# Extra constant products on TensorE between the pieces of a twelve-block decoder, with the order of the pieces on every engine laid out anew

### What is the reference?

```python
x = x + _L0_attn_ref(_layernorm(x, axis=-1), L0_attn_W_qkva, L0_attn_gamma)
x = x + _L0_xattn_ref(_layernorm(x, axis=-1), ctx_1024, ...)
x = x + _L0_ffn_ref(_layernorm(x, axis=-1), ...)
x = x + _L1_attn_ref(_layernorm(x, axis=-1), ...)
x = x + _L1_xattn_ref(_layernorm(x, axis=-1), ctx_1024, ctx_1024, ...)
x = x + _L1_ffn_ref(_layernorm(x, axis=-1), L1_ffn_weight)
x = x + _L2_attn_ref(_layernorm(x, axis=-1), ...)
x = x + _L2_xattn_ref(_layernorm(x, axis=-1), ctx_1024, mask_BxS2_ik0, ...)
x = x + _L2_ffn_ref(_layernorm(x, axis=-1), ...)
x = x + _L3_attn_ref(_layernorm(x, axis=-1), ...)
x = x + _L3_xattn_ref(_layernorm(x, axis=-1), ctx_1024, ctx_1024, mask_BxS2_ik1, ...)
x = x + _L3_ffn_ref(_layernorm(x, axis=-1), ...)
return x
```

### What was edited?

`keep_warm` puts extra products on TensorE's list ahead of chosen pieces. Each multiplies the constant matrices `centre` and `ident` (128x128 by 128x128, fp32) into the first 128 columns of a PSUM bank; nothing reads the result. `WARM` lists 215 positions in threes: how many pieces after the last one, how many products, and from which stream's banks. 188 of the positions have products, 752 in all. Every block has a string `SPARE` with one character for each of its TensorE pieces, that names a bank of its stream in which nothing is held at that point. The extra products wait for nothing and signal nothing. The strings of `RUNS` are replaced for all five engines; the pieces and their number are the same, their interleaving is another. The `SPARE` strings of most classes and the strings of `RUNS` and `WARM` are cut here.

```diff
 class Sub:
...
+    SPARE = ""
+
     def __init__(self, core, prev, s, turn):
...
 class L1Attn(Sub):
...
+    SPARE = "333333333333---3-12220--1--3--3311"
+
     STEPS = 16
...
 class L2Ffn(Sub):
...
+    SPARE = "333322--33--3--3--3--3--3--3--2"
+
     TILES = 3
...
 RUNS = dict(
-    sp="111121451121451121451122111111",
-    pe="212311414122424151114122314221124241114111412212111123241222229111111112111112111223213121225251121217111111"
...
+    sp="111121453245324511222112",
+    pe="2123114141224241515121314121124341515111121112122226132222e1121211122512113181111212713812122611212131121214"
...
-    act="2131241231227131112111124231312111311211642122512312113231112111112f112113423611t113912333411111122132313341"
...
+    act="213124123122713131112121113221721212313421227112113311227e1133116423412412x133431421215112312111412221131135"
...
-    dve="21321121147413d14312613231133231c11161521112212343615313111121111111111111111111111111111121111b121211151311122"
...
+    dve="21321121147413h31162631361112111c2317221234511a15113211121112111211121112111211121112111211121a1111321111232"
...
-    pool="11431222431222431222332211")
+    pool="1155225411125522431211")
+
+WARM = ("711270z00z00q20z00o10220h603d02b11d12b12d1731v112c11a1121410140f20120130120320e10770l20d20130210d41941830810"
...
-def alternate(streams, runs):
+def alternate(streams, runs, between=None):
 
+    done = [0, 0]
     for n, run in enumerate(runs.replace("\n", "")):
         for _ in range(int(run, 36)):
+            if between:
+                between(done)
             next(streams[n % 2])
+            done[n % 2] += 1
     for program in streams:
         assert next(program, None) is None
 
 
+def keep_warm(eng, k, spare):
+
+
+    places = [[int(d, 36) for d in WARM[j:j + 3]] for j in range(0, len(WARM), 3)]
+    ahead = itertools.accumulate(p[0] for p in places)
+    at = {n: p[1:] for n, p in zip(ahead, places) if p[1]}
+
+    def between(done):
+        number, s = at.get(sum(done), (0, 0))
+        for _ in range(number):
+            bank = k.psum[s][int(spare[s][done[s]])]
+            eng.matmul(bank[:, 0:128], k.const("centre"), k.const("ident"), start=True, stop=True)
+
+    return between
+
+
...
-        both = lambda eng, name, program: alternate([stream(eng, s, program) for s in S], RUNS[name])
+        both = lambda eng, name, program, between=None: alternate([stream(eng, s, program) for s in S], RUNS[name], between)
+        spare = ["".join(u.SPARE for u in jobs[s]) for s in S]
...
             @block.tensor
             def _(eng):
-                both(eng, "pe", lambda u: u.pe_program(eng))
+                both(eng, "pe", lambda u: u.pe_program(eng), keep_warm(eng, k, spare))
```

More of the change, by code:

```diff
@@ L1 @@
+import itertools
 from contextlib import ExitStack
@@ L324 @@
 class L0Attn(Sub):
+    SPARE = "3333-"
     SPLIT = 2.0 ** -56
@@ L441 @@
 class L0Xattn(Sub):
+    SPARE = "3333---1---333311--30---30---30330001-333333311--30---30---303"
     HEADS, DH = 8, 64
@@ L856 @@
 class L0Ffn(Sub):
+    SPARE = "33332223033331-0-1-0-1-0013"
     E, CAP, HID = 8, 10, 4
@@ L1077 @@
 class L1Xattn(Sub):
+    SPARE = "3322-11---33"
     def __init__(self, core, prev, s, turn):
@@ L1262 @@
 class L3Xattn(Sub):
+    SPARE = "33-213"
     def __init__(self, core, prev, s, turn):
@@ L1644 @@
 class L2Xattn(Sub):
+    SPARE = "333333332---22-2---22-2---22-2123"
     def __init__(self, core, prev, s, turn):
@@ L1718 @@
 class L3Attn(Sub):
+    SPARE = "333331133332---22-2---22-2---22-2123"
     def __init__(self, core, prev, s, turn):
@@ L1791 @@
 class L2Attn(Sub):
+    SPARE = "333311111--00-3333332--32---2112"
     def __init__(self, core, prev, s, turn):
@@ L2544 @@
 class L3Ffn(Sub):
+    SPARE = "333322222222222"
     def __init__(self, core, prev, s, turn):
@@ L2638 @@
 class L1Ffn(Sub):
+    SPARE = "1333"
     def __init__(self, core, prev, s, turn):
@@ L2895 @@
-    pool="11431222431222431222332211")
-def alternate(streams, runs):
+    sp="111121453245324511222112",
+    pe="2123114141224241515121314121124341515111121112122226132222e1121211122512113181111212713812122611212131121214"
+        "111611224161113122211142612112212311145141611171122111123244143232313331111114331111112241122122111211222222"
+        "112222221121121111111223121211111221421121212211321111123121212242415121421413231123231113222211315151212111"
+        "212631214322312212411113141214141114111421112211111212141426161112113543112123311615121112321211242142113321"
+        "324151113121224131126111211242323151411132323233251332121114161211212122124223312323111211232112211211111111"
+        "121411132323533323231121231421221222231311232211112312212121211111115111211144312112211112412212113228132321"
+        "e21113121223111221114141111115152515221135431121233116151211123212112421421133213241612111212241311261112112"
+        "423231514111112211111212151332121113111113341111112242152122211311122122122221211121111111122112121211111221"
+        "421121212211421133212121124431421321232311131311232221111141112121511121222413112324112121231412a21113121225"
+        "121221514112121314251525121111131231122214161111111313141217111112317112332351211251122213112121511161126111"
+        "211111121311136111131416131111121111121311131324131113112211111122242113333333433343312111122411121713111327"
+        "3212112121211i",
@@ new lines @@
+    act="213124123122713131112121113221721212313421227112113311227e1133116423412412x133431421215112312111412221131135"
+        "472121212321262512112111111221122112211221122112211321211321341211113121144242512381212618211313122122335241"
+        "3521722512123411121811214o431131342221212321224231411112t1334142113351114221232444252721111c1331142121321321"
+        "13221122133322211123341212422216412112113413221433132531111113123113323162164336212172131132119o431131342221"
+        "212321224231411112t13341421133511142112112111324131921111411142611211213121122132112211221122112223121132111"
+        "22121111312114724231133132122521141a31321331311123137721211412531211331122314o4212353324111111341211o1121161"
+        "2115411111122132313341233226131173111d241113111412151114121311211622224222422242511321341514121126231e",
@@ new lines @@
+    dve="21321121147413h31162631361112111c2317221234511a15113211121112111211121112111211121112111211121a1111321111232"
+        "61121111121724321536114111313111151118111531152121421233111113111141217121a11173311361111131c111371122623232"
+        "122422111221611232121211112112111111111111112112111111111111112112111111113331332d1a115214g16111111112122132"
+        "4241211313313223121119254h13234231211511d36111111411111c211121111127252111144343221313a131112131123112411121"
+        "6161132111181b4131411121121222244734613131111311151114211115221112232316112311111121911121219112223111211231"
+        "114151i2333133331327112212141414316112235111121211221211122211121221121211211112112111111331332d1a11531333k3"
+        "131312125332174112121c15251525331223111111112418111714221131351461111111111111d37123234431215291311121311121"
+        "3111213111216161132111181b4131411121121222244734613131111311151114211117221111222316112311111121911121219112"
+        "223111211231114151i23433161314112212243422121131125336111212112111121122121111211211112112111121115321511c2a"
+        "13115214g16111111112125142124124162112261125152a3521173313221121331k123181b121171314732311333121611211428141"
+        "211131211131211131211161431h11111311341131123214271214112216112511121111111111111112111211161216111121223111"
+        "4316112111212191119112417355163211e11186162333132821193a21162321333c11111a3353235353535251214326111211121311"
+        "3a1a356111711111411112121y",
@@ new lines @@
+    pool="1155225411125522431211")
+WARM = ("711270z00z00q20z00o10220h603d02b11d12b12d1731v112c11a1121410140f20120130120320e10770l20d20130210d41941830810"
+        "h70e31y10670130z00e20j10j10z00y10z00n30710470560z00i30z00a40l819712a1240330s31340650120320150510l311511g1110"
+        "180310140h203206702k0711611351l90120330110130z00z00a80220220z00v10z00c71z00z00z00l30z00l10130t10510921881971"
+        "2a1240330s31340650120320150510l311511g1110180310140k206702k0711611351l90120330110130z00z00a10190110210510z00"
+        "q10j10z00z00z00q20j50580z00n10z00121d21151541131310570140120r11321121440190h20150250120360h106101e0611711110"
+        "e102901101101a0651111511421611411721g10260z00321z00d20a60z00q11150630130j30m102a1111131121261491311111361")
```

### What does the profiler show before the change?

How to read it: one execution, slowest core, us unless ns; L and a number is a source line. 1 busy time by engine, 2 the same in 40 slices (tenths; PEclk the granted TensorE clock), 3 DMA queues, 4 the chain that set the end, 5 groups by cost and what they waited for, 6 DMA issues and landing times.

```text
span 2925.2 us, 51422 instructions
## 1 busy us (share of the span) xinstructions
PE 2573.2 (88%) x21914; PEld 1483.6 (51%) x21914; DVE 1672.5 (57%) x3598; ACT 1253.2 (43%) x2062; POOL 143.6 (5%) x116
## 2 busy tenths in 40 slices
PE   5997789999998878999999787899999987799998
PEld 2654255555654434555566343455555642455655
DVE  3437855555635676454554667646465368655465
ACT  3353344453444424444434342445443443445442
POOL 0000010000000001010000010100000001100010
PEclk9998779999998878978999887899999987869998
DMA  5001000001000100000100010000010010000000
GB/s 200 2 1 65 4 6 7 1 10 68 11 5 1 65 5 5 7 1 15 62 14 1 1 65 5 6 6 6 10 63 14 1 65 1 1 2 1 1 1 8
DMA packets 16708, 59.42 MB, mean 20 GB/s; under 512 B 9568, under 2 KB 9696, under 8 KB 15072
## 3 DMA queue, kind: packets, MB, share of 16 engines
q1 hardware_dynamic: 16336, 53.85, 5.1%
q10 hardware_dynamic: 144, 2.28, 0.2%
HBM read 54.02 MB, written 2.10 MB: 19 GB/s over the span
## 4 chain that ended last, share of the span: by engine, by line
PE 71%; DVE 17%; ACT 8%; issue 2%; POOL 1%; DVEq 0%; ACTq 0%
PE psum L2426 11%; PE psum L2437 5%; PE psum L229 3%; DVE tmp L2359 3%; PE psum L235 3%; PE psum L524 2%; PE psum L546 2%; PE psum L1482 2%; PE psum L1437 2%; PE psum L507 2%; DVE tmp L2486 2%; PE psum L1854 2%; PE psum L1469 2%; PE psum L486 2%; PE psum L888 2%
## 5 line engine op out<-in xcount | busy, mean ns | idle before, releaser
L2426 PE MATMUL psum<-h,moe_weights 128*128 128x512 f32 x768 | 366.3, 615 | 25.6 <-DVE tmp L2486 19.8
L2426 PEld LDWEIGHTS psum<-h,moe_weights 128*128 128x128 f32 x768 | 139.4, 194 | 178.2 <-issue 132.7
L2392 DVE SCALAR_TENSOR_TENSOR tmp<-psum,tmp 128x128 f32<-128x128 f32 x448 | 125.7, 343 | 172.3 <-PE psum L2437 158.1
L2437 PEld LDWEIGHTS psum<-moe_weights,tmp 128*128 128x128 f32 x1536 | 179.5, 192 | 22.8 <-issue 21.0
L2437 PE MATMUL psum<-moe_weights,tmp 128*128 128x128 f32 x1536 | 183.5, 276 | 0.2
L2486 DVE TENSOR_TENSOR tmp<-tmp,psum 128x1536 f32<-128x1536 f32 x64 | 112.2, 1754 | 99.1 <-PE psum L2426 98.9
L2359 DVE TENSOR_TENSOR_SCAN tmp<-tmp 128x512 f32<-128x512 f32 x128 | 156.2, 1221 | 2.6
L258 ACT ACTIVATE tmp<-psum 128x512 f32<-128x512 f32 x104 | 61.9, 595 | 217.1 <-PE psum L229 216.9
L200 ACT ACT_TABLE_LOAD x105 | 134.7, 1283 | 20.2 <-PEq L2950 18.4
L235 PE MATMUL psum<-tmp,consts 128*128 128x512 f32 x208 | 116.4, 650 | 20.1 <-ACT tmp L258 19.9
L2175 PE MATMUL psum<-tmp,consts 64*128 64x512 f32 x256 | 88.8, 754 | 41.7 <-DVE tmp L2355 37.5
(11 more groups left out here) (367 smaller groups left out, 4942.4 us busy)
## 6 DMA issues: line engine op xcount, KB each, us to landing
moe_weights<-moe_d SPq DMA_DIRECT2D x4, 4612.0 KB, 13.5
moe_weights<-moe_d SPq DMA_DIRECT2D x4, 4120.0 KB, 12.8
weights<-weights_d SPq DMA_DIRECT2D x1, 2243.0 KB, 19.3
weights<-weights_d ACTq DMA_DIRECT2D x1, 2228.0 KB, 13.2
tmp<-x_t SPq DMA_DIRECT2D x8, 256.0 KB, 3.4
c<-ctx_t SPq DMA_DIRECT2D x8, 256.0 KB, 3.1
ctok<-ctx_tok SPq DMA_DIRECT2D x8, 256.0 KB, 2.7
fill<-mask SPq DMA_DIRECT2D x32, 64.0 KB, 2.8
```

Source lines behind the costliest of these rows:

```text
L2426: mm = eng.matmul(k.psum[s][c][:], k.weight("l2f_w1" if name == "u" else "l2f_w3")[:, at:at + 128], k.b("h", s), start=True, stop=True)
L2437: mm = eng.matmul(k.psum[s][3][:, t * 128:(t + 1) * 128], k.b(f"t{9 + c}", s)[:, t * 128:(t + 1) * 128], k.weight("l2f_w2")[:, at:at + 128 ...
```

### How long did it take before?

| | |
|---|---|
| time, median of 3 runs | 2939.68 us (2911.62 to 2943.35) |
| profiled execution, its own time | 2927.06 us |
| its span | 2925.2 us |
| mean granted TensorE clock | 0.900 |
| PE busy | 2573.2 us (88%) |
| DVE busy | 1672.5 us (57%) |
| ACT busy | 1253.2 us (43%) |
| chain that ended last | PE 71%, DVE 17%, ACT 8%, issue 2%, POOL 1% |

### What happened to the run time?

The edit saved 4.5% of the run time.

The changed kernel takes 2796.02 us, median of 4 runs (2790.26 to 2807.19), against 2934.14 us (2911.62 to 2943.35) for the kernel before over 4 runs: a ratio of 0.9545, 95% interval 0.948 to 0.961. That is 138 us less; the prediction had 85 us less, with a range that holds the measured time.

What follows compares the result with a forecast made beforehand. TensorE was taken to bound most of the kernel, busy 2573 of 2925 us and 71% of the chain of waits. 2940 - 100 (clock) + 45 (products' cost) - 30 (new order) = 2855 us, range 2760 to 2955 us.

Steps and rivals of the forecast that it cites:

- main term: On TensorE: extra products hold the clock up in two thirds of low stretches, saving 145 us of work, 100 on path.
- the new order's own term: In the interleaving of pieces: the new order, made for other durations than before, gives 30 us of gain.
- Time at the low clock: On TensorE: a mean clock of 0.90 with levels 0.5 and 1.0 means about 20% of the span, 585 us, at the lower.
- What the products cost: In TensorE's 352 us of idle time: 752 products at 0.24 us, 180 us, a quarter of it, 45 us, delaying ready pieces.
- The way to the other side: On TensorE: clock stays 0.90, half of 180 us on path, order gives nothing, 3030 us; slower by over 1%: chance 0.12.

### Why was the prediction right, and where its terms were off?

The prediction said that the kernel would get faster by about 85 us, because constant products in TensorE's gaps hold its clock up; the kernel got faster by 138 us, ratio 0.9545 (0.948 to 0.961), and the measured 2796 us lie in the predicted range of 2760 to 2955 us. The mechanism is the one that was named; three sizes in the main term were too low, and the new order's own term had the wrong sign.

**The main cause** is the clock. The mean granted clock rose from 0.900 to 0.978, and TensorE's own products went from 2573 to 2362 us of busy time (2391 us if the time in which they overlap with extra products is counted for them). With the same products at the same places cut from 128 to 4 columns, the clock was 0.876 and the time 3033 us: the order and the number and places of the products were the same, and the whole gain was gone and more.

**Time at the low clock.** The prediction took 20% of the span, 585 us, at the lower level, from the mean of 0.900. The trace's clock records give 583 us within the span. Right.

**What holding the clock gives back.** This is the term that was mis-sized. The prediction had TensorE busy for three quarters of the time at the low clock, the products covering two thirds of it, and 70% of the saving on the path: 145 us of TensorE's work, 100 us of time. All three factors were too low. TensorE had been busy for 498 of the 583 us, 85%. 124 us were left at the low clock, so nearly four fifths were covered. And 427 of the 498 busy us, 86%, stood in the chain of waits. Measured, the work fell by 182 to 211 us. In the chain, the kernel's own products had 427 us at the low clock before and 70 us after; half of the difference, an estimate from the two levels of the clock, is 178 us where 100 us stood.

**What the products cost.** The prediction had 0.24 us for one, 180 us in all, and 45 us of it on the path. Measured: 215 us in all, 0.29 us for one, and 38 us in the chain of waits. About right in size. Together with the 178 us above this comes to 140 us of gain, near the 135 us by which the two profiled spans differ. That the cost is so little is not a property of the products but of their places. With the old order and 679 products ahead of the same pieces, they stood in the chain with 142 us, and the kernel took 2978 us, 1.5% slower than before, although the clock was up at 0.924.

**What the new order gives.** The prediction had 30 us of gain for it, added as a term of its own. As a term of its own that is wrong in sign: the new order without the products took 2986 us, ratio 1.0168 (1.0109 to 1.0228), at a clock of 0.875. The forecast had 100 - 45 + 30 us of gain; the sizes measured in the chain are 178 - 38, with nothing over for the order. So the order's 30 us made up, by luck, for a part of what the clock's term was short of. With products put by one rule ahead of the pieces before which TensorE had stood still for over 0.5 us, for 80% of each gap, the new order took 2825 us and the old one 2868 us, so there it was worth 43 us, a part of which is clock (0.955 to 0.964 against 0.937 to 0.951 over four executions each). The two parts of the change don't add up. The order alone makes the kernel slower by 1.7%, and the products alone, ahead of the pieces that suit the new order, by 1.5%; together they make it 4.5% faster. Products alone in the old order's own gaps make it 1.5% faster. So the products need places that fit the order, and in these runs the new order pays only with products in its gaps.

**The way to the other side** that the prediction named was that the products come too late or too few for the clock, which stays at 0.90, and half of their 180 us falls on the path: 3030 us. The change did not go that way, but two of the runs show its parts. With the products ahead of the same pieces in the old order, 142 of 207 us fell on the path, more than half, while the clock rose. With the products of 4 columns the clock was not held and 163 of 257 us fell on the path, and the kernel took 3033 us.

What stays open: why the new order has more time at the low clock than the old one when neither has products (749 us against 583 us, by the clock records), why the order pays once the products are in, beyond its higher clock, and whether other places than these would reach the last 124 us.

### What carries over to other kernels?

Where the trace shows TensorE at 0.5 of its clock for 20% of the span and busy for most of that time, idle gaps cost twice: once as gaps and once in the products behind them. Products on constants into free banks give that back (here 182 to 211 us of TensorE's time for 38 us on the path; with 4 columns instead of 128 they gave nothing back), but only if they lie ahead of the pieces that wait in this very order; take the places from the idle time of the trace of the same order, and look in the chain of waits afterwards for how many of them got in. When a change has two parts, ask what each is worth in the presence of the other.

### What did the hardware show beyond that?

A product of 4 columns is hardly cheaper than one of 128. At the full clock the extra products were busy for 0.26 us each with 4 columns and for 0.28 us each with 128, and their weight loads have the same median of 192 ns. In all, the 752 narrow ones were busy for even longer (257.4 against 215.3 us), because nearly half of them ran at the lower clock, where one took 0.45 us and its weight loads had a median of 333 ns.

In this kernel a high busy share did not mean a held clock. With the 4-column products TensorE was busy for 94% of the span, more than in any other run, and its mean clock was 0.876, with 749 us at the lower level. The longest time that a piece other than those of the setup waited in it was 5.2 us. So the idle time that a profile shows was not enough to tell whether the clock would be held; the granted clock of the run itself is what to read.
